# Two issuing engines for the last quarter's transfers: half on SyncE, half on ScalarE, in an eight-core attention kernel

## The chip, the cores and the metric

One Trainium2 chip, eight cores, one image of the batch on each; the cores share nothing while they run. The metric is the device time of one execution in microseconds, taken by the slowest core. Before the change it was 524.66 us, the median of three runs (523.67 to 524.79).

## The reference

The input is (8, 512, 32, 32): per image 512 channels by 1024 pixels. Two attention layers follow each other. Layer 0 normalises in groups first; layer 1 takes its input as it is. Cut to what matters:

```python
# layer 0
xn = group_norm(x2, gn_w, gn_b)                       # 32 groups of 16 channels
qkv = einsum('oc,bct->bot', qkv_w, xn) + qkv_b        # 8 heads of 64
weight = softmax(einsum('bct,bcs->bts', q * s, k * s))
h = einsum('bts,bcs->bct', weight, v)
out = (x2 + einsum('oc,bct->bot', proj_w, h) + proj_b) / sqrt(2)
# layer 1
qkv = xr @ w_qkv + b_qkv
attn = softmax(einsum('bihd,bjhd->bijh', q, k) * scale)
out = einsum('bijh,bjhd->bihd', attn, v) @ w_proj + b_proj
return out + x
```

## The kernel before, in words

Everything is kept in SBUF. The residual stream is `acc` (four chunks of 128 channels by 1024 pixels), and `xs` holds its rounded part and the remainder, since every projection is done as three float32r products. The heads go in four pairs. A layer has 32 steps (`STEPS`), eight for each pair: in one step TensorE makes the scores of 128 query pixels for both heads of the pair (`scores`, L318), VectorE their maxima (L524), ScalarE the exponentials with the row sums (`exps`, L410), GpSimd scales them (L694), and VectorE transposes them in 32 x 32 blocks into `blocks` (`turn`, L538).

Such a transpose turns each block in its own place. To have keys on the partitions, the blocks must still move to other partitions, and that is done by DMA. Two steps make a **quarter** (256 query pixels of one pair); there are 16 quarters in a layer, numbered `g` = 0 to 31 over both. For each quarter SyncE (SP) issues 16 transfers in `shuffle(g)` (L239): from each of four groups `a` of 32 partitions to each of four groups `to`, 128 KB each, in pieces of 512 bytes, from `blocks[g % 3]` to `pt[g % 2]`. SP first waits for `blocks_ready` (raised by the quarter's last transpose) and, from `g` = 2 on, for `pt_used` to reach `g - 1` (raised by ScalarE in `keep_o`, L434, when the attention that read the buffer has ended). Every transfer adds 16 to `landed[g % 2]`. TensorE waits for all 16 of them in `attend` (L327) before the quarter's 32 attention matmuls (L331). SP then waits until the quarter before has landed (`moved`, L242 to L245) and frees its blocks for VectorE.

The result of a quarter's attention goes through ScalarE (`keep_o`: L435 rounds it, L436 keeps it whole), GpSimd's remainder (`rest_o`, L710), two output projections on TensorE (`project_out`, L346, six matmuls each) and VectorE's adds into `acc` (L548).

The order on each engine is written out by `schedule` and the lists below it. The end of a layer does not fit in the 32 steps, and is `TAIL` (projections of the first and second quarter of the last pair, and the third quarter's attention), `LATE` (the third's projections and the last quarter's attention) and `LAST` (its projections). In layer 0 the first projections of layer 1, `k` and `q` of pair 0 (`EARLY`), stand ahead of `LATE` and of `LAST`. They need `acc` finished, a half of the pixels at a time: ScalarE's `finish` (L451, four for a half), then VectorE's rounding (`split_hi`, L615) and the remainders, of two chunks on GpSimd (L699) and of two on VectorE (L620). In layer 1 `finish` makes the output, which SP stores (L254), eight stores of 256 KB.

ScalarE's order at a layer's end (L499 to L512) is: `keep_o` of the last pair's second quarter, four `finish` of half 0, `keep_o` of the third quarter, `k` of the next layer, `keep_o` of the last quarter, `q` of the next layer, four `finish` of half 1.

ScalarE also issues DMAs of its own: a step's weights (`load_stage`, L204, 128 rows of 2 KB), never at the end of a layer.

Of the kernel before, what the change touches and what calls it, by code (L numbers as in the profile page):

```python
# [19 lines left out]
QUAD = 32  # L20
# [7 lines left out]
QUARTERS = 4 * PAIRS  # L28
# [54 lines left out]
def build(nc, x, w, b, gn, pb, y):  # L83
# [6 lines left out]
    NB = T // QUAD  # L90
    assert D == 64 and KC == 4 and PAIRS == 4 and HALF == BANK and NC8 == 8

    with ExitStack() as ctx:  # L93
        def sb(name, shape, dt=F32):
            return ctx.enter_context(nc.sbuf_tensor(name, shape, dt))

        def sem(name):
            return ctx.enter_context(nc.semaphore(name))
# [11 lines left out]
        blocks = [sb(f"probs_blocks{i}", [P, NB, 2, 2, QUAD]) for i in range(3)]  # L110
        pt = [sb(f"probs_t{i}", [P, NC8, 4, 2, 2 * QUAD]) for i in range(2)]
# [29 lines left out]
        blocks_ready = sem("blocks_ready")  # L141
        blocks_free = sem("blocks_free")
        landed = [sem(f"landed{i}") for i in range(2)]
        pt_used = sem("pt_used")
# [38 lines left out]
        def first_w(n):  # L183

            return pt[0][:].rearrange("p c a h i -> p (c a h i)")[:, n * BANK:(n + 1) * BANK].rearrange("p (k m) -> p k m", k=KC)
# [7 lines left out]
        def passes(layer):  # L193

            used = [found for found in WEIGHTS if found[1] < PAIRS or layer + 1 < LAYERS]
            return [(len(WEIGHTS) * layer + n, *found) for n, found in enumerate(used)]
# [3 lines left out]
        def load_stage(queue, n):  # L200

            found = [(kind, g) for m, kind, g in every_pass if m == n]
            for kind, g in found:
                queue.dma_start(stage[n % 2][:].rearrange("p k m -> p (k m)"), w[g, :, KINDS.index(kind), :]).then_inc(stage_ready[n % 2], 16)  # L204

        def landings(g):

            return 16 * 16 * (g // 2 + 1)

        def quarter_cols(quarter):  # L210

            return slice(quarter * 256, (quarter + 1) * 256)
# [3 lines left out]
        @block.sync  # L216
        def _(sp):

            for c in range(KC):
                for half in range(2):  # L220
                    sp.dma_start(acc[:, c, halves[half]], x[c * P:(c + 1) * P, halves[half]]).then_inc(acc_ready[c], 16)
            for n, (kind, pair) in enumerate(FIRST_W):
                sp.dma_start(first_w(n).rearrange("p k m -> p (k m)"), w[pair, :, KINDS.index(kind), :]).then_inc(w_first[n], 16)
            sp.dma_start(bias[:], b.rearrange("t p j -> p t j")).then_inc(params, 16)
            sp.dma_start(gnw[:], gn[0]).then_inc(params, 16)
            sp.dma_start(gnb[:], gn[1]).then_inc(params, 16)
            sp.dma_start(obias[:], pb.rearrange("l p c -> p l c")).then_inc(params, 16)
            for n in range(2):
                load_stage(sp, n)

            def shuffle(g):

                sp.wait_ge(blocks_ready, 1).then_inc(blocks_ready, -1)
                if g > 1:

                    sp.wait_ge(pt_used, g - 1)
                for a in range(4):
                    for to in range(4):
                        sp.dma_start(pt[g % 2][to * QUAD:(to + 1) * QUAD, :, a, :, :].rearrange("p c h i -> p c (h i)"),  # L239
                                     blocks[g % 3][a * QUAD:(a + 1) * QUAD, to:NB:4, :, :, :].rearrange("p j h b i -> p j (h b i)")).then_inc(landed[g % 2], 16)  # L240

            def moved(g):  # L242

                sp.wait_ge(landed[g % 2], landings(g))
                sp.sem_inc(blocks_free, 1)  # L245

            for g in range(LAYERS * QUARTERS):
                shuffle(g)
                if g > 0:
                    moved(g - 1)  # L250
            for half in range(2):
                for c in range(KC):
                    sp.wait_ge(out_ready, 1).then_inc(out_ready, -1)
                    sp.dma_start(y[c * P:(c + 1) * P, halves[half]], acc[:, c, halves[half]]).then_inc(stored, 16)  # L254
            sp.wait_ge(stored, 2 * KC * 16)
# [141 lines left out]
        def _(act):  # L397
# [8 lines left out]
            def exps(layer, u):  # L406

                n = 2 * layer * STEPS + u
                act.wait_ge(max_ready, 1).then_inc(max_ready, -1)  # L409
                nc.scalar.activation(probs[u % 3][:], ps_s[n % SLOTS][:], ACT.Exp, bias=neg_max[:, u % 2:u % 2 + 1],  # L410
                                     accum_out=row_sum[:, u % 2:u % 2 + 1]).then_inc(exp_done, 1)

            def keep_qk(layer, key):

                kind, pair, half = key
                n = bank[layer, key]
                act.wait_ge(to_act, 1).then_inc(to_act, -1)
                nc.scalar.activation((qs if kind == "q" else ks)[:, pair % 2, halves[half]], ps_m[n][:], ACT.Identity, bias=bias_at(layer, pair, "qk".index(kind)),
                                     scale=SCALE if kind == "q" else 1.0).then_inc(small_free[n], 1)

            def keep_v(layer, key):

                _, two, i = key
                n = bank[layer, key]
                act.wait_ge(to_act, 1).then_inc(to_act, -1)
                nc.scalar.activation(vst[:, 2 * two:2 * two + 2, 2 * i:2 * i + 2, :].rearrange("p r c m -> p c r m"),
                                     ps_m[n][:].rearrange("p (c r m) -> p c r m", c=2, r=2), ACT.Copy).then_inc(small_free[n], 1)

            def keep_o(layer, key):

                _, p, quarter = key
                n = bank[layer, key]
                act.wait_ge(to_act, 1).then_inc(to_act, -1)  # L433
                act.sem_inc(pt_used, 1)  # L434
                nc.scalar.activation(o_hi[:, quarter % 2, :], ps_m[n][:, 0:256], ACT.Identity, bias=bias_at(layer, p, 2))  # L435
                own(nc.scalar.activation(o_sum[:, quarter % 2, :], ps_m[n][:, 0:256], ACT.Identity, bias=bias_at(layer, p, 2)))  # L436
                act.sem_inc(small_free[n], 1)
                act.sem_inc(o_out, 1)

            def take(layer, key):  # L440
                if key[0] in "qk":
                    keep_qk(layer, key)
                elif key[0] == "v":
                    keep_v(layer, key)
                elif key[0] == "pv":
                    keep_o(layer, key)
# [15 lines left out]
            def next_stage(n):  # L462

                act.wait_ge(stage_used[n % 2], 1).then_inc(stage_used[n % 2], -1)
                load_stage(act, n + 2)
# [12 lines left out]
            for layer in range(LAYERS):  # L478
                for key in FRONT:
                    take(layer, key)  # L480
                before = []
                for step in range(STEPS):
                    inputs = [key for key in before if key[0] in "qkv"]
                    exps(layer, 2 * step)
                    for key in inputs[:1]:
                        take(layer, key)
                    exps(layer, 2 * step + 1)
                    for key in inputs[1:] + [key for key in before if key[0] == "pv"]:
                        take(layer, key)
                    for n, kind, pair, at in passes(layer):  # L490
                        if at + 1 == step:
                            next_stage(n)
                    for n, kind, pair, at in passes(layer):
                        if at == step:

                            act.wait_ge(stage_ready[n % 2], 16).then_inc(stage_ready[n % 2], -16)
                            round_w(kind, pair, stage[n % 2][:])
                    before = steps[layer][step]
                for key in before:  # L499
                    take(layer, key)  # L500
                for c in range(KC):
                    finish(layer, 0, c)
                for key in TAIL:
                    take(layer, key)
                if layer + 1 < LAYERS:
                    take(layer + 1, EARLY[0])
                for key in LATE:
                    take(layer, key)
                if layer + 1 < LAYERS:
                    take(layer + 1, EARLY[1])  # L510
                for c in range(KC):
                    finish(layer, 1, c)  # L512
# [285 lines left out]
```

## Time and profile before

| what | value |
|---|---|
| median of three runs | 524.66 us |
| the profiled execution | 525.33 us |
| its span on the slowest core (5) | 523.5 us |
| spans of the eight cores | 518.8 to 523.5 us |
| mean granted TensorE clock, core 5 | 0.966 |
| TensorE matmuls busy | 453.4 us (87%) |
| VectorE busy | 375.9 us (72%) |
| GpSimd busy | 317.9 us (61%) |
| ScalarE busy | 245.3 us (47%) |
| DMA queue of SP (q1) | 72.93 MB, 67.3% of the 16 engines' span |
| DMA queue of ScalarE (q10) | 6.82 MB, 7.3% |

Times are microseconds from the start of the span. PE is TensorE's matmuls and PEld its weight loads, DVE is VectorE, ACT ScalarE, POOL GpSimd and SP SyncE; a "q" behind the name is the engine's sequencer, which waits, signals and issues DMAs. The share of busy time is a mean over the whole program, while the change acts at two places of some twenty microseconds each: the ends of the two layers. So the timeline of those stretches is what to read, and in it which wait ends last. The granted clock is the share of full speed that TensorE was allowed in a stretch.

### The profile page before, as it was taken

How to read it: one execution, taken by the hardware profiler on the slowest of the kernel's cores; microseconds unless marked ns; L12 is line 12 of the kernel's file. 1: busy time of each engine (PE TensorE's matmuls, PEld its weight loads, DVE VectorE, ACT ScalarE, POOL GpSimd, SP SyncE). 2: the span in 40 equal slices, each digit the busy share in tenths (PEclk: the TensorE clock that was granted, in tenths of full speed). 3: DMA queues.
4: the chain of work that ended last, by engine and by line, in shares of the span. 5: the costliest groups of instructions: out<-in, count | busy, mean ns of one | idle time of the engine just before them, and what ended most of it. 6: DMA issues, size and time to landing. Idle time of an engine off the chain costs nothing. (4 is left out here: it accounts for less than half of the span.)

```text
span 523.5 us, 8392 instructions; the slowest of 8 cores (518.8 to 523.5 us)
## 1 busy us (share of the span) xinstructions
PE 453.4 (87%) x2692; PEld 291.6 (56%) x2692; DVE 375.9 (72%) x496; ACT 245.3 (47%) x425; POOL 317.9 (61%) x209
## 2 busy tenths in 40 slices
PE   0297999999999998887889899999999999887763
PEld 0174777656555564444567567755666655443542
DVE  4652775689988989988534676688899898889511
ACT  0523564555555565544223565455545545445122
POOL 0531675687877788877222576587877867677300
PEclk9999999999999999998899999999999999989777
DMA  8400079689998999999820069598898787787782
GB/s 194 88 1 1 20 167 207 130 164 208 204 189 183 182 198 205 168 227 223 175 53 2 20 121 208 124 182 203 185 211 183 176 186 176 169 181 176 163 202 80
DMA packets 147820, 80.29 MB, mean 153 GB/s; under 512 B 10560, under 2 KB 141632, under 8 KB 147776
## 3 DMA queue, kind: packets, MB, share of 16 engines
q1 hardware_dynamic: 144032, 72.93, 67.3%
q10 hardware_dynamic: 3744, 6.82, 7.3%
q8 instruction: 22, 0.36, 0.3%
q14 instruction: 22, 0.18, 0.2%
HBM read 10.51 MB, written 2.10 MB: 24 GB/s over the span
## 5 line engine op out<-in xcount | busy, mean ns | idle before, releaser
L694 POOL TENSOR_TENSOR probs<-probs,row_inv 128x1024 f32<-128x1024 f32 x128 | 242.0, 1893 | 130.9 <-POOLq L693 72.0
L410 ACT ACTIVATE probs<-ps_scores,neg_max 128x1024 f32<-128x1024 f32 x128 | 142.8, 1116 | 148.8 <-ACTq L409 148.1
L524 DVE TENSOR_REDUCE neg_max<-ps_scores 128x1 f32<-128x1024 f32 x128 | 154.9, 1211 | 80.2 <-DVEq L523 80.2
L538 DVE STREAM_TRANSPOSE probs_blocks<-probs 128x1024 f32<-128x1024 f32 x128 | 156.9, 1226 | 10.0 <-POOL probs L694 9.7
L318 PE MATMUL ps_scores<-k_heads,q_heads 64*128 64x512 f32 x512 | 129.9, 626 | 18.3 <-ACT probs L410 16.6
L331 PE MATMUL ps_small<-probs_t,v_pixels 128*64 128x256 f32 x1024 | 124.1, 397 | 2.8 <-PEq L264 2.8
L331 PEld LDWEIGHTS ps_small<-probs_t,v_pixels 128*64 128x64 f32 x1024 | 74.8, 143 | 42.4 <-issue 9.3
L318 PEld LDWEIGHTS ps_scores<-k_heads,q_heads 64*128 64x128 f32 x512 | 44.4, 187 | 71.0 <-issue 48.2
L346 PE MATMUL ps_small<-o_hi,w_o 128*128 128x256 f32 x256 | 64.5, 316 | 15.5 <-PEq L264 15.5
L346 PEld LDWEIGHTS ps_small<-o_hi,w_o 128*128 128x128 f32 x256 | 46.1, 200 | 56.2 <-issue 56.1
L548 DVE TENSOR_TENSOR acc<-ps_small,acc 128x512 f32<-128x512 f32 x64 | 42.3, 661 | 38.0 <-DVEq L546 37.9
L286 PE MATMUL ps_small<-xs,w_k 128*128 128x512 f32 x192 | 49.9, 411 | 10.0 <-PEq L285 8.5
L300 PEld LDWEIGHTS ps_small<-w_v,xs 128*128 128x128 f32 x384 | 47.6, 194 | 8.4 <-issue 8.2
L300 PE MATMUL ps_small<-w_v,xs 128*128 128x256 f32 x384 | 49.8, 288 | 0.0
L286 PE MATMUL ps_small<-xs,w_q 128*128 128x512 f32 x192 | 47.7, 400 | 0.6 <-PEq L264 0.4
L286 PEld LDWEIGHTS ps_small<-xs,w_k 128*128 128x128 f32 x192 | 36.4, 196 | 20.6 <-issue 13.4
L710 POOL TENSOR_TENSOR o_lo<-o_sum,o_hi 128x256 fp32r<-128x256 f32 x32 | 23.6, 738 | 37.8 <-POOLq L709 37.8
L286 PEld LDWEIGHTS ps_small<-xs,w_q 128*128 128x128 f32 x192 | 36.0, 192 | 10.1 <-issue 2.8
L346 PE MATMUL ps_small<-o_lo,w_o 128*128 128x256 f32 x128 | 37.5, 293 | 0.0
L435 ACT ACTIVATE o_hi<-ps_small,bias 128x256 fp32r<-128x256 f32 x32 | 15.0, 467 | 34.4 <-ACTq L433 34.4
L346 PEld LDWEIGHTS ps_small<-o_lo,w_o 128*128 128x128 f32 x128 | 25.8, 201 | 0.1
L410 ACT ACTIVATION_READ_ACCUMULATOR probs<-ps_scores,neg_max 128x1 f32 x128 | 24.6, 193 | 0.0
(55 smaller groups left out, 192.9 us busy)
## 6 DMA issues: line engine op xcount, KB each, us to landing
probs_t<-probs_blocks SPq DMA_DIRECT2D x512, 128.0 KB, 3.5
w_stage<-w ACTq DMA_DIRECT2D x26, 256.0 KB, 5.0
acc<-x SPq DMA_DIRECT2D x8, 256.0 KB, 6.1
y<-acc SPq DMA_DIRECT2D x8, 256.0 KB, 3.0
probs_t<-w SPq DMA_DIRECT2D x4, 256.0 KB, 9.1
w_stage<-w SPq DMA_DIRECT2D x2, 256.0 KB, 6.2
bias<-b SPq DMA_DIRECT2D x1, 12.0 KB, 7.9
gnw<-gn SPq DMA_DIRECT2D x1, 2.0 KB, 7.6
```

The lines of the kernel that those rows point to most:

```text
L286: last = nc.tensor.matmul(out[:], wt[kind][:, wl, k, :], xs[:, xl, k, halves[half]], start=n == 0, stop=n == len(terms) - 1)
L300: last = nc.tensor.matmul(out[:, i * 256:(i + 1) * 256], xs[:, xl, k, pixels], wv[:, wl, k, :], start=m == 0, stop=m == len(terms) - 1)
L318: last = nc.tensor.matmul(ps_s[(first + h) % SLOTS][:, halves[half]], qs[rows, p % 2, qb * P:(qb + 1) * P], ks[rows, p % 2, halves[half]], ...
L331: last = nc.tensor.matmul(out[h * D:(h + 1) * D, 0:256], vst[:, p, c, h * D:(h + 1) * D], pt[quarter % 2][:, c, :, h, :].rearrange("p a (b ...
L346: last = nc.tensor.matmul(out[:, i * 256:(i + 1) * 256], wo[p % 2][:, wl, 2 * part + i, :], o[:, quarter % 2, :], start=n == 0, stop=n == 2)
L410: nc.scalar.activation(probs[u % 3][:], ps_s[n % SLOTS][:], ACT.Exp, bias=neg_max[:, u % 2:u % 2 + 1], accum_out=row_sum[:, u % 2:u % 2 + ...
L435: nc.scalar.activation(o_hi[:, quarter % 2, :], ps_m[n][:, 0:256], ACT.Identity, bias=bias_at(layer, p, 2))
L524: nc.vector.tensor_reduce(neg_max[:, u % 2:u % 2 + 1], ps_s[(2 * layer * STEPS + u) % SLOTS][:], AX_X, ALU.max, negate=True).then_inc(max_ ...
L538: done = nc.vector.transpose(blocks[g % 3][:, :, u % 2, u // 2 % 2, :], probs[u % 3][:].rearrange("p (j i) -> p j i", i=QUAD))
L548: add = nc.vector.tensor_tensor(at, ps_m[n][:].rearrange("p (c q) -> p c q", c=2), at, ALU.add)
L694: nc.gpsimd.tensor_tensor(probs[u % 3][:], probs[u % 3][:], row_inv[:, u % 8:u % 8 + 1].to_broadcast([P, T]), ALU.mult).then_inc(probs_rea ...
L710: nc.gpsimd.tensor_tensor(o_lo[:, quarter % 2, :], o_sum[:, quarter % 2, :], o_hi[:, quarter % 2, :].bitcast(F32), ALU.subtract).then_inc( ...
```

## The change

Of the 16 transfers of the last quarter of each layer (`g` = 15 and 31) SP issues those of the source groups 0 and 1, and ScalarE those of 2 and 3. ScalarE does so behind the `keep_o` of the second quarter of the last pair and ahead of the four `finish` of half 0, and waits for `blocks_ready` and `pt_used` itself. So that two engines can wait for `blocks_ready`, nobody takes it down any more, and each waits for the count of the quarter.

```diff
+        def move_blocks(queue, g, a):
+
+            for to in range(4):
+                queue.dma_start(pt[g % 2][to * QUAD:(to + 1) * QUAD, :, a, :, :].rearrange("p c h i -> p c (h i)"),
+                                blocks[g % 3][a * QUAD:(a + 1) * QUAD, to:NB:4, :, :, :].rearrange("p j h b i -> p j (h b i)")).then_inc(landed[g % 2], 16)
...
             def shuffle(g):
 
-                sp.wait_ge(blocks_ready, 1).then_inc(blocks_ready, -1)
+                sp.wait_ge(blocks_ready, g + 1)
                 if g > 1:
 
                     sp.wait_ge(pt_used, g - 1)
-                for a in range(4):
-                    for to in range(4):
-                        sp.dma_start(...)
+                for a in range(2 if g % QUARTERS == QUARTERS - 1 else 4):
+                    move_blocks(sp, g, a)
...
                 for key in before:
                     take(layer, key)
+                last = QUARTERS * (layer + 1) - 1
+                act.wait_ge(blocks_ready, last + 1)
+                act.wait_ge(pt_used, last - 1)
+                for a in (2, 3):
+                    move_blocks(act, last, a)
                 for c in range(KC):
                     finish(layer, 0, c)
                 for key in TAIL:
```

## Rows read from the trace of the kernel before

**Rows 1.** Spans in us and mean granted clocks of two of the eight cores

```profile
core 0: 520.3 us, clock 0.969
...
core 5: 523.5 us, clock 0.966
```

**Rows 2.** Timeline of core 5, end of layer 0: start us, us, engine, line, operation

```profile
249.70 1.25 DVE L538 STREAM_TRANSPOSE probs_blocks<-probs 128x1024 f32<-128x1024 f32 x1 [0.61 <-POOL probs L694]
...
253.54 0.47 ACT L435 ACTIVATE o_hi<-ps_small,bias 128x256 fp32r<-128x256 f32 x1 [6.53 <-ACTq L433]
253.91 0.47 ACT L436 ACTIVATE o_sum<-ps_small,bias 128x256 f32<-128x256 f32 x1
254.73 0.72 POOL L710 TENSOR_TENSOR o_lo<-o_sum,o_hi 128x256 fp32r<-128x256 f32 x1 [5.07 <-POOLq L709]
257.91 2.93 ACT L451 ACTIVATE acc<-acc,obias,oscale 128x512 f32<-128x512 f32 x4 [3.53 <-ACTq L450]
259.72 2.83 POOL L699 TENSOR_TENSOR xs<-acc,xs 128x512 fp32r<-128x512 f32 x2 [4.27 <-POOLq L698]
261.44 0.97 PE L286 MATMUL ps_small<-xs,w_k 128*128 128x512 f32 x3
261.70 0.47 ACT L435 ACTIVATE o_hi<-ps_small,bias 128x256 fp32r<-128x256 f32 x1 [0.87 <-ACTq L433]
263.58 2.32 PE L286 MATMUL ps_small<-xs,w_k 128*128 128x512 f32 x9 [1.18 <-PEq L285]
267.73 3.67 PE L331 MATMUL ps_small<-probs_t,v_pixels 128*64 128x256 f32 x32
```

**Rows 3.** The 16 issues of layer 0's last quarter: ns min/median/max, first and last start

```profile
L239 SPq DMA_DIRECT2D probs_t<-probs_blocks x16: 586/605/612, 253.5 to 263.2; - x16
...
DMA to landing us min/median/max: 2.4/2.5/2.6
```

**Rows 4.** Timeline of core 5, end of layer 1

```profile
492.68 0.47 ACT L435 ACTIVATE o_hi<-ps_small,bias 128x256 fp32r<-128x256 f32 x1 [6.33 <-ACTq L433]
496.99 3.67 PE L331 MATMUL ps_small<-probs_t,v_pixels 128*64 128x256 f32 x32 [0.43 <-PEq L264]
497.06 2.93 ACT L451 ACTIVATE acc<-acc,obias,oscale 128x512 f32<-128x512 f32 x4 [3.54 <-ACTq L450]
500.85 0.47 ACT L435 ACTIVATE o_hi<-ps_small,bias 128x256 fp32r<-128x256 f32 x1 [0.87 <-ACTq L433]
503.07 0.36 PE L346 MATMUL ps_small<-o_hi,w_o 128*128 128x256 f32 x1 [2.41 <-PEq L264]
504.45 0.31 PE L346 MATMUL ps_small<-o_hi,w_o 128*128 128x256 f32 x1
506.75 5.95 PE L331 MATMUL ps_small<-probs_t,v_pixels 128*64 128x256 f32 x32 [1.99 <-PEq L264]
515.11 0.56 PE L346 MATMUL ps_small<-o_hi,w_o 128*128 128x256 f32 x1 [2.41 <-PEq L264]
517.60 0.41 PE L346 MATMUL ps_small<-o_hi,w_o 128*128 128x256 f32 x1
```

**Rows 5.** Issues of layer 1's last quarter: all 16, then the last one

```profile
L239 SPq DMA_DIRECT2D probs_t<-probs_blocks x16: 586/599/1457, 492.6 to 503.8; - x16
...
L239 SPq DMA_DIRECT2D probs_t<-probs_blocks x1: 602/602/602, 503.8 to 503.8; - x1
...
DMA to landing us min/median/max: 2.9/2.9/2.9
```

**Rows 6.** Issues of 128 rows of 2 KB: ScalarE's weights, SP's output

```profile
L204 ACTq DMA_DIRECT2D w_stage<-w x25: 339/339/351, 66.1 to 409.5; - x25
...
L254 SPq DMA_DIRECT2D y<-acc x8: 332/346/560, 504.6 to 521.0; - x8
```

**Rows 7.** Stretches of core 5 (two) and core 0 (one): busy, granted clock, DMA share, GB/s

```profile
500.60:504.60 4.00, 1.59 (x14) 1.48 (x12) 0.43 (x1) 0.84 (x2) 0.72 (x1) 1.00 0.80 172
506.80:511.00 4.20, 4.20 (x20) 2.62 (x22) 0.00 (x0) 0.00 (x0) 0.00 (x0) 0.50 0.69 175
...
506.80:509.30 2.50, 2.50 (x28) 1.95 (x24) 0.00 (x0) 0.00 (x0) 0.00 (x0) 1.00 0.91 243
```

**Rows 8.** Stretches of core 5, with a DMA backlog and without

```profile
241.00:244.00 3.00, 1.30 (x8) 0.77 (x6) 2.47 (x4) 1.92 (x5) 1.87 (x2) 1.00 1.22 222
...
259.00:262.00 3.00, 3.00 (x26) 2.15 (x23) 2.58 (x4) 2.13 (x4) 2.28 (x2) 1.00 0.90 204
```

More of the change, by code:

```diff
@@ L231, in shuffle @@
             def shuffle(g):
-                sp.wait_ge(blocks_ready, 1).then_inc(blocks_ready, -1)
+                sp.wait_ge(blocks_ready, g + 1)
                 if g > 1:
                     sp.wait_ge(pt_used, g - 1)
-                for a in range(4):
-                    for to in range(4):
-                        sp.dma_start(pt[g % 2][to * QUAD:(to + 1) * QUAD, :, a, :, :].rearrange("p c h i -> p c (h i)"),
-                                     blocks[g % 3][a * QUAD:(a + 1) * QUAD, to:NB:4, :, :, :].rearrange("p j h b i -> p j (h b i)")).then_inc(landed[g % 2], 16)
+                for a in range(2 if g % QUARTERS == QUARTERS - 1 else 4):
+                    move_blocks(sp, g, a)
             def moved(g):
```

## The prediction

> **What bounds the kernel now.** I read the spans and granted clocks of the cores first [rows 1]: the slowest core is 5, at 523.5 us, and core 0, with the same program, needs 3.2 us less. Then the timeline of core 5 in the only two places where the change acts: the end of layer 0 and the end of layer 1. Everywhere else the program's order is as before.
>
> At the end of layer 0 TensorE does the attention of the third quarter of the last pair (L331), then the first three matmuls of layer 1's `k` (L286), then stops for 1.18 us and goes on with the other nine at 263.58 [rows 2]. It waits there for layer 1's input: ScalarE's four `finish` operations (L451, from 257.91), the casts behind them and GpSimd's remainders (L699, from 259.72). The last quarter's own attention begins at 267.73. Its sixteen transfers were issued from 253.5 to 263.2 and land 2.5 us after their issue [rows 3], so the last is there at 263.2 + 2.4 = 265.6, about 2.1 us before TensorE comes to it. Here the transfers bind nothing, and ScalarE's `finish` does.
>
> At the end of layer 1 it is otherwise [rows 4]. TensorE ends the third quarter's attention at 496.99 + 3.67 = 500.66, waits 2.41 us for ScalarE and GpSimd, does the twelve matmuls of L346 from 503.07 to 504.76, and then stops for 1.99 us until 506.75. The last of the sixteen transfers, issued at 503.8, landed 2.9 us later, at 506.7 [rows 5]: this wait is on the landing. What follows (attention, keep, projection, add, finish, store) is one chain to the end of the span.
>
> **Term 1, the wait and the eight issues on ScalarE at the end of layer 0.** The two waits cost nothing: the last transpose ended at 249.70 + 1.25 = 250.95, and `pt_used` is raised by ScalarE itself just before L435 at 253.54 [rows 2]. The eight issues cost. SP's sixteen take (263.2 - 253.5) / 15 = 0.647 us each [rows 3]. No row shows ScalarE issue this shape. It issues the weight loads (128 rows of 2 KB) in 0.339 us, and SP issues the same-shaped rows of `y` in 0.332 at the least [rows 6]. Two queues, one price for one shape: so I take SP's 0.645 for ScalarE as well, with 0.34 as the lower bound and, if the queue pushes back, SP's longest issue in this stretch of the trace, 1.457 [rows 5], as the upper.
>
> ScalarE is free at 253.91 + 0.47 = 254.38, and the signal that it gives next starts GpSimd's L710 at 254.73 [rows 2]; the first issue stands at about 254.7. Eight by 0.645 is 5.2, so it ends at 259.9 and the first `finish` begins at about 260.0 in place of 257.91: the idle time of 3.53 us ahead of it hid the rest. That is **+2.1 us**. Queued behind are the four `finish`, and for them wait VectorE's casts, both remainders and TensorE's nine matmuls, which go from 263.58 to about 265.7. ScalarE's keep of the third quarter moves from 261.70 to the end of the four, 260.0 + 2.93 = 262.9, but its projection comes behind the nine matmuls (now 265.7 + 2.3 = 268.0) and is not late for it. From there on all of layer 1 hangs on TensorE's chain, and nothing takes the 2.1 back. The two transfers' halves, landed earlier, save nothing: there were already 2.1 us to spare.
>
> **Term 2, the clock there.** TensorE ran this stretch at the full granted clock. With the change it stands from about 261.5 to 263.2, does three matmuls, and stands again until 265.7: some 3.2 us idle in place of 1.2. At the end of layer 1, where it stood 2.41 us, worked 1.69 and stood again, the granted clock of core 5 was 1.00 from 500.60 to 504.60 and 0.50 from 506.80 to 511.00, and core 0, whose second wait was shorter, had 1.00 in its last attention [rows 7]. So a fall to half (from 2.4 to 1.2 GHz) can follow. Its price by rows: the last attention takes 5.95 us at half [rows 4] and 3.67 at full [rows 2], 2.3 more; bounds 0 and +2.3. Since before the change no such fall came here, I take **+0.8**.
>
> **Term 3, the end of layer 1.** SP issues eight of the sixteen, from 492.6 on, and ScalarE the others from about 492.68 + 1.2 = 493.9 to 499.1. The first `finish` moves from 497.06 to 499.2 (+2.1), the fourth ends at 502.1, and the keep of the third quarter goes from 500.85 to 502.15, +1.3. Through GpSimd's remainder this moves L346 from 503.07 to 504.4, its end from 504.76 to 506.1. The landing: one queue alone brought 204 GB/s at a DMA share of 0.90; with a backlog it brought 222 [rows 8]. 128 KB at 222 GB/s is 0.59 us, at 204 it is 0.64. So with two queues feeding the engines, the sixteen land from 495.5 on in 15 x 0.59 = 8.9, the last at 504.4. `y`'s first half, now issued from about 500, shares the engines with them and may add up to 1.5. Either way they are there by 506.1 at the latest, and the last attention starts at about 506.1, released now by ScalarE's late keep, in place of 506.75: **-0.65**. Bounds: -1.9 (ScalarE not late, landing early) and +1.5 (issues drawn out).
>
> The Trainium skill, in "DMA: Bandwidth & Descriptors", section "Issuing engines are not separate DMA queues", speaks against this change: transfers of different issuing engines run on the same 16 DMA engines, and issuing from several saves only the issue time. By that rule alone, with the landing left at 506.7, term 3 would be 0 and the sum 0.65 higher. The trace agrees in so far as the share was already 0.90 with one queue.
>
> **Term 4, the clock at the end.** TensorE's first idle time there grows from 2.41 to 3.7 us, the second (1.99) is gone. Cores with half clock in the last attention paid 2.3 there, and core 5 paid again in the last L346 (515.11 to 518.01 = 2.9, against 1.69) [rows 4]. With unbroken work behind the pause the half clock should end sooner, but it will catch L346, and cores that had escaped may not. Bounds -3.5 and +1.2; I take **-0.6** for the slowest core.
>
> **Removed and other.** SP's decrement of `blocks_ready` is gone; it cost nothing beside issues of 0.6 us. SP has eight issues fewer in each of the two groups, 5.2 us; it then frees blocks and issues `y` earlier, and nobody waits for either: `y`'s last four transfers are issued at the very end as before.
>
> **Sum:** +2.1 + 0.8 - 0.65 - 0.6 = **+1.65 us**. The profiled execution took 525.33 us (span 523.5 and 1.8 around it), 0.67 over the median of 524.66. On the profiled execution it would be 526.98; set on the median, **526.3 us**, slower by 0.3%. About 0.2% (1.05 us) is what a measurement of this kernel can tell from no change.
>
> **The rivals.**
> A. *The clock gives it back.* Term 2 is 0 and the slowest core keeps the full clock in its last attention: 2.1 - 0.65 - 2.3 = -0.85, or, with term 2 as taken, 0. That makes 523.8 to 524.7, within 0.2%. For it: cores 0 and 5 differ by 3.2 us through little else. Against it: the longer first pause. Chance 0.25.
> B. *Faster: an issue is cheap on ScalarE.* At 0.34 us each the eight end at 257.4, before the 257.91 at which `finish` begins anyway; nothing is late at either layer's end, and the last attention starts when L346 ends, 504.85 in place of 506.75: -1.9, so 522.8. It decides at (257.9 - 254.7) / 8 = 0.40 us for one issue. For it: ScalarE's 0.339. Against it: that was for half as many rows, and SP's own prices for both shapes differ in the same way. Chance 0.08.
> C. *The DMA engines bind.* Two queues of 512 B pieces land no faster than one, and `y`'s stores come between: the last attention starts at 506.75 or a little after. Sum +2.3 to +3.3: 527.0 to 528.0. For it: the share of 0.90. Against it: 222 GB/s under backlog. It is the page's rule above, made a mechanism. Chance 0.10.
> D. *The issues are drawn out.* Eight transfers a queue are handed over in 5.2 us and the engines need 9; if ScalarE's queue pushes back as SP's did at 1.457 us, eight take up to 11.7 and each end is late by up to 254.7 + 11.7 - 257.9 = 8.5: 529 to 540. Against it: the median of SP's issues is 0.60 in both groups [rows 3, 5]. Chance 0.05.
> That the change does nothing is ruled out, as both waits on ScalarE are already met and the issues are then made.
>
> **How the numbers follow.** The forecast, 526.3 with its own range of 525.7 to 527.8, has 0.52. The range reaches from A's lower side, 524.0, to the forecast with term 2 at its bound and term 4 at nothing, 529.1 (524.66 + 2.1 + 2.3 + 0). Faster 0.08 (B), within 0.2% 0.25 (A), slower 0.67 (forecast, C, D).
>
> **What would show it.** Right: ScalarE's issues at 0.60 us each on its queue, eight ahead of L451; L451's first start about 6.4 us behind the keep's in place of 4.4 at both ends; the gap ahead of nine L286 matmuls over 1 us later; the last attention following L346 without a pause. Wrong: issues below 0.40 us; L451 as early as before; a wait on the landing ahead of the last attention that has not shrunk; or a granted clock of 1.00 through both ends on every core.

## The result, and the profile after

The changed kernel is slower: 1.0233 of the kernel before, 95% interval [1.0202, 1.0265], at 535.69 to 537.24 us. Some executions of either kernel fall into a slower state, in which the cores of one die or of both show a lower granted clock (two of this kernel's did, at 557.01 and 601.59); they are left out of every ratio here. Measured once more on another chip it was 1.0172, [1.0152, 1.0193]. The changed kernel took the same time there, 535.05 to 536.68, and the kernel before was slower, 527.3 in place of 524.7. The forecast was 526.3 in a range of 524.0 to 529.1: the sign was right, the size was not.

The profiled execution took 537.24 us and its slowest core, 0, spans 535.5. First the timeline of core 0 at the end of layer 0, ScalarE, TensorE and GpSimd (lines are shifted: L439 was L435, L455 was L451, L290 was L286, L335 was L331, L708 was L699); it answers to [rows 2].

```profile
254.24 0.47 ACT L439 ACTIVATE o_hi<-ps_small,bias 128x256 fp32r<-128x256 f32 x1 [6.65 <-ACTq L437]
254.61 0.47 ACT L440 ACTIVATE o_sum<-ps_small,bias 128x256 f32<-128x256 f32 x1
255.38 6.85 ACTq L213 DMA_DIRECT2D probs_t<-probs_blocks  x8
262.36 2.93 ACT L455 ACTIVATE acc<-acc,obias,oscale 128x512 f32<-128x512 f32 x4 [7.28 <-ACTq L454]
265.19 0.45 ACT L439 ACTIVATE o_hi<-ps_small,bias 128x256 fp32r<-128x256 f32 x1
...
265.33 0.94 PE L290 MATMUL ps_small<-xs,w_k 128*128 128x512 f32 x3 [3.12 <-PEq L289]
268.50 4.18 PE L290 MATMUL ps_small<-xs,w_k 128*128 128x512 f32 x9 [2.23 <-PEq L289]
...
274.70 1.52 PE L335 MATMUL ps_small<-probs_t,v_pixels 128*64 128x256 f32 x12
```

The "keep" below is `keep_o` of the last pair's second quarter, from which everything is counted (L439 at 254.24; before, L435 at 253.54). The first issue stands 1.1 us behind it, as forecast. The eight issues then last 6.85 us and not 5.2, so the first `finish` begins 8.1 us behind the keep in place of 4.4: 3.7 late, not 2.1. The nine matmuls begin at 14.3 in place of 10.0, so 4.2 late, and take 4.18 us in place of 2.32. The last attention starts at 20.5 in place of 14.2, 6.3 us late: 4.2 from the later start of the nine matmuls, 1.9 from their length, 0.2 behind them.

The issues of that quarter, ScalarE's eight and SP's eight, ns min/median/max, and their times to landing (compare [rows 3]):

```profile
L213 ACTq DMA_DIRECT2D probs_t<-probs_blocks x8: 632/864/1062, 255.4 to 261.3; - x8
...
DMA to landing us min/median/max: 2.7/4.2/4.6
...
L213 SPq DMA_DIRECT2D probs_t<-probs_blocks x8: 585/700/987, 254.2 to 259.6; - x8
...
DMA to landing us min/median/max: 2.4/4.1/4.8
```

Both queues' issues are drawn out, from 0.60 to medians of 0.86 and 0.70, and a transfer lands up to 4.8 us behind its issue, where with one queue it was 2.4 to 2.6 at this end. In order of time, the first five issues of the two queues overlap each other and still take 0.59 to 0.74 us; the eleven later ones, whose transfers land 3.8 to 4.8 us after their issue, take 0.62 to 1.06. Two queues issuing at once is therefore not by itself what draws an issue out. SP's issue of 1.457 us before the change [rows 5] came with no other queue issuing, its transfer landing 3.3 us later. That issues wait for transfers that have not landed fits these numbers; no run isolates it. Then stretches of core 0 (length; busy us and count of PE, PEld, DVE, ACT, POOL; granted clock; DMA share; GB/s), to set beside [rows 7, 8] and this one of core 5 before, over its nine matmuls:

```profile
262.00:268.00 6.00, 4.57 (x26) 3.42 (x26) 3.31 (x5) 1.23 (x3) 1.68 (x2) 1.00 0.47 107
```

Core 0, changed kernel:

```profile
258.00:261.00 3.00, 2.57 (x25) 2.01 (x26) 0.93 (x2) 0.00 (x0) 0.00 (x0) 1.00 1.09 256
...
266.50:273.00 6.50, 4.50 (x12) 3.66 (x13) 2.46 (x3) 0.20 (x1) 1.31 (x2) 0.50 0.00 0
...
297.20:300.60 3.40, 3.08 (x8) 1.18 (x8) 0.23 (x2) 1.91 (x5) 1.89 (x1) 0.50 0.00 0
471.30:474.70 3.40, 3.40 (x14) 1.70 (x12) 3.38 (x6) 2.28 (x4) 2.50 (x3) 0.51 0.85 198
...
515.60:522.40 6.80, 5.79 (x26) 4.36 (x28) 1.38 (x2) 0.00 (x0) 0.71 (x1) 0.50 0.15 54
```

In the first row two queues move 256 GB/s, where [rows 8] have 204 with one and 222 with one and a backlog. Over the whole quarter the gain is smaller: from the first landing to the last, one transfer lands every 0.59 us, where before one was issued every 0.645. The second row is the half clock behind TensorE's two waits, where before the clock was 1.00. The third and fourth are two further stretches at half clock, later in layer 1. Such stretches are not new: before the change four of the eight cores had one at 290 to 292, and all had some between 458 and 491. And the end of layer 1 on core 0 (answering to [rows 4]):

```profile
503.51 0.47 ACT L439 ACTIVATE o_hi<-ps_small,bias 128x256 fp32r<-128x256 f32 x1 [6.73 <-ACTq L437]
504.68 6.77 ACTq L213 DMA_DIRECT2D probs_t<-probs_blocks  x8
511.59 2.92 ACT L455 ACTIVATE acc<-acc,obias,oscale 128x512 f32<-128x512 f32 x4 [7.24 <-ACTq L454]
514.42 0.45 ACT L439 ACTIVATE o_hi<-ps_small,bias 128x256 fp32r<-128x256 f32 x1
...
516.61 0.55 PE L350 MATMUL ps_small<-o_hi,w_o 128*128 128x256 f32 x1 [5.10 <-PEq L268]
...
519.10 0.41 PE L350 MATMUL ps_small<-o_hi,w_o 128*128 128x256 f32 x1
519.44 5.14 PE L335 MATMUL ps_small<-probs_t,v_pixels 128*64 128x256 f32 x32
```

ScalarE's issues there:

```profile
L213 ACTq DMA_DIRECT2D probs_t<-probs_blocks x8: 632/891/937, 504.7 to 510.5; - x8
...
DMA to landing us min/median/max: 2.6/4.2/4.6
```

Here the transfers did land earlier, the last of them 11.2 us behind the keep (510.5 + 4.2 - 503.5; before, 12.7 to 14.0 on the eight cores). It helped nothing: TensorE's wait for the third quarter's remainder grew from 2.41 to 5.10 us, the twelve projections behind it took 2.9 us in place of 1.7 at the half clock of the last row above, and the last attention starts 15.9 us behind the keep, where before it was 12.8 to 14.1, with no wait for the landing left.

Where the 12.0 us between the slowest cores went (core 5 before, core 0 after; differences of starts in their two timelines):

| piece | before | after | difference |
|---|---|---|---|
| start to layer 0's second-quarter keep | 253.5 | 254.2 | +0.7 |
| from there to layer 0's last attention | 14.2 | 20.5 | +6.3 |
| from there to layer 1's keep | 224.9 | 228.8 | +3.9 |
| from there to the end | 30.8 | 32.0 | +1.2 |

The first piece lies ahead of everything that the change touches: before the change it is 251.9 to 253.5 on the eight cores, after it 251.1 to 254.2.

The third piece is not the same on all cores: six of the eight have 225.7 to 225.8 (before, 224.9 to 226.7), and only cores 0 and 2, whose clock fell at 297.2 and at 295.5, have 228.8. It goes with the time that the core spent at half clock within it, in the traces of all the kernels of this document: 224.8 to 225.8 us where that was 10 us, 226.7 to 227.5 where it was 14, 228.6 to 228.9 where it was 17. (Two cores of the change's second profile, at 228.6 with 10, had a clock of 0.81 for 23 us besides.) Core 5 before had 10, cores 0 and 2 after had 17.

### The profile page after: what moved, and what is told of

It is laid out like the page before. It is cut to its first block and busy times, and to the rows that moved or that the text cites. A ratio compares the mean times of both kernels' runs of the same rounds, so it can differ in the third digit from the quotient of the medians.

```text
span 535.5 us, 8392 instructions; the slowest of 8 cores (528.0 to 535.5 us)
## 1 busy us (share of the span) xinstructions
PE 458.8 (86%) x2692; PEld 293.4 (55%) x2692; DVE 376.4 (70%) x496; ACT 244.9 (46%) x425; POOL 317.3 (59%) x209
## 5 line engine op out<-in xcount | busy, mean ns | idle before, releaser
L322 PE MATMUL ps_scores<-k_heads,q_heads 64*128 64x512 f32 x512 | 135.2, 649 | 18.3 <-ACT probs L414 16.6
L335 PE MATMUL ps_small<-probs_t,v_pixels 128*64 128x256 f32 x1024 | 123.9, 397 | 1.0 <-PEq L268 0.8
L335 PEld LDWEIGHTS ps_small<-probs_t,v_pixels 128*64 128x64 f32 x1024 | 74.8, 143 | 40.4 <-issue 7.9
L322 PEld LDWEIGHTS ps_scores<-k_heads,q_heads 64*128 64x128 f32 x512 | 46.0, 193 | 73.0 <-issue 50.1
L350 PE MATMUL ps_small<-o_hi,w_o 128*128 128x256 f32 x256 | 65.0, 319 | 18.2 <-PEq L268 18.2
L290 PE MATMUL ps_small<-xs,w_k 128*128 128x512 f32 x192 | 51.5, 420 | 14.5 <-PEq L289 12.6
L290 PEld LDWEIGHTS ps_small<-xs,w_k 128*128 128x128 f32 x192 | 37.6, 203 | 25.5 <-issue 17.9
L290 PE MATMUL ps_small<-xs,w_q 128*128 128x512 f32 x192 | 46.7, 393 | 0.6 <-PEq L268 0.6
L290 PEld LDWEIGHTS ps_small<-xs,w_q 128*128 128x128 f32 x192 | 35.1, 188 | 9.8 <-issue 2.8
L439 ACT ACTIVATE o_hi<-ps_small,bias 128x256 fp32r<-128x256 f32 x32 | 14.9, 466 | 31.8 <-ACTq L437 31.8
```

The costliest lines, as they stand in the source:

```text
L290: last = nc.tensor.matmul(out[:], wt[kind][:, wl, k, :], xs[:, xl, k, halves[half]], start=n == 0, stop=n == len(terms) - 1)
L322: last = nc.tensor.matmul(ps_s[(first + h) % SLOTS][:, halves[half]], qs[rows, p % 2, qb * P:(qb + 1) * P], ks[rows, p % 2, halves[half]], ...
L335: last = nc.tensor.matmul(out[h * D:(h + 1) * D, 0:256], vst[:, p, c, h * D:(h + 1) * D], pt[quarter % 2][:, c, :, h, :].rearrange("p a (b ...
L350: last = nc.tensor.matmul(out[:, i * 256:(i + 1) * 256], wo[p % 2][:, wl, 2 * part + i, :], o[:, quarter % 2, :], start=n == 0, stop=n == 2)
```

## The experiments

Each ratio is to the kernel before, run on the same chip beside it (its median there 526.1 to 527.3 us). The offsets are read off each core's timeline: microseconds from the start of the second quarter's keep, lowest and highest of eight cores. The times in the expectations were worked out on the first measurement's 524.66 us, and the kernel before took 1.5 to 2.7 us more on these chips, so each time is compared here as a ratio to 524.66.

| kernel | `finish`, layer 0 | last attention, layer 0 | last attention, layer 1 | ratio [95%] |
|---|---|---|---|---|
| before | 4.4 | 14.2 | 12.8 to 14.1 | |
| the change | 8.1 to 8.4 | 19.8 to 20.5 | 15.8 to 16.1 | 1.0233 [1.0202, 1.0265] |
| again, other chip | 8.0 to 8.2 | 19.8 to 20.2 | 15.7 to 16.1 | 1.0172 [1.0152, 1.0193] |
| layer 0 alone | 7.9 to 8.3 | 19.9 to 20.5 | 12.7 to 13.3 | 1.0093 [1.0067, 1.0120] |
| layer 1 alone | 4.4 | 14.2 | 15.8 to 16.1 | 1.0025 [0.9995, 1.0056] |
| ScalarE busy, SP issues all | 7.9 | 19.7 to 20.3 | 15.7 to 15.8 | 1.0139 [1.0071, 1.0208] |
| one after the other | 6.6 to 6.7 | 18.2 to 19.3 | 15.6 to 16.1 | one execution, 535.5 us |
| waits filled | 8.2 to 8.3 | 18.4 to 18.6 | 16.1 to 17.0 | 1.0141 [1.0116, 1.0165] |
| behind finish | 4.4 | 15.3 to 15.5 | 18.6 to 19.5 | 1.0122 [1.0102, 1.0143] |
| four of sixteen | 4.4 | 14.2 | 12.3 to 13.1 | 0.9953 [0.9930, 0.9975] |
| four, layer 1 alone | 4.4 | 14.2 | 12.3 to 13.1 | 0.9953 [0.9938, 0.9968] |
| four, end filled | 4.4 to 4.6 | 14.2 (two: 16.2, 16.5) | 12.3 to 12.4 | 0.9933 [0.9917, 0.9949] |
| four in layer 1, filled | 4.4 | 14.2 to 14.3 | 12.3 to 12.4 | 0.9925 [0.9910, 0.9941] |

**Layer 0 alone, layer 1 alone.**

```diff
-                for a in range(2 if g % QUARTERS == QUARTERS - 1 else 4):
+                for a in range(2 if g == QUARTERS - 1 else 4):        # the other: 2 * QUARTERS - 1
...
+                if layer == 0:                                        # the other: layer == 1
+                    last = QUARTERS * (layer + 1) - 1
...
```

> Only layer 0's last quarter is split; layer 1's sixteen transfers are all SP's again. Theory I (ScalarE's eight issues take 0.83 us each in place of the 0.645 that I had taken, which makes the four finish 3.7 us late, and the longer wait of TensorE halves its granted clock for some microseconds behind it): nearly all of the 12 us comes from this end, since layer 1 hangs on it. The last attention of layer 0 starts 20 us behind the second quarter's keep in place of 14.2, and the time is 531 to 535 us. Rival II (the loss is made at the end of layer 1, where the last attention now waits for ScalarE's late keep): at most 526.5 us. Rival III (the split raises cost in both places about alike): 530 to 531.

> Only layer 1's last quarter is split. Theory I: the tail alone pays, +0.5 to +2 us (the last attention starts 15.9 to 16.1 us behind the keep in place of 12.8 to 14.1, partly given back by an earlier end of the half clock): 525 to 527. Rival II: 530 or more. Rival III: 530 to 531.

Layer 0 alone costs 0.93%, with an interval of 0.67 to 1.20. Rival II (at most 0.35%) falls. Theory I's 531 to 535 us are 1.2 to 2.0%, which the interval only touches at its upper end, and rival III's 1.0 to 1.2% lie inside it. Layer 1 alone costs 0.25%, an interval that touches no change and excludes rival III. So more of the loss is made at the end of layer 0, but not nearly all of it, as theory I had it: about 5 us. The new way of counting `blocks_ready` is in all these kernels, and in "layer 1 alone" the end of layer 0 is at 4.4 and 14.2 as before, so it costs nothing there. The two add to 1.2%, and both together gave 1.7 to 2.3%. The profiles show why for one part. With layer 0 alone, the stretch from layer 1's keep to the end took 26.9 to 28.1 us; with layer 1 alone, 31.1 to 32.0, and with both, 31.3 to 32.0. Before it was 26.8 to 30.8, and the cores that came last had the most. The split in layer 1 thus costs some 4 us against a tail that runs well, and only 1 against the tail that the slowest core had before. Why tails with the split in layer 0 alone all ran well was not tried. The granted clock fell at other places of the work when the work was shifted: the last attention took 3.7 to 4.6 us with layer 0 alone and 4.4 to 5.1 with layer 1 alone, where before it took 3.7 to 6.3.

**ScalarE busy, SP issues all.** SP issues all sixteen. ScalarE copies `probs0` into itself, which is work that the reference does not have.

```diff
-                for a in (2, 3):
-                    move_blocks(act, last, a)
+                for width in (T, T, T, T, T, HALF):
+                    own(nc.scalar.activation(probs[0][:, 0:width], probs[0][:, 0:width], ACT.Identity))
```

> SP issues all sixteen as before the change. ScalarE does six useless copies of probs0 into itself in the place of its eight issues, about as long (some 6.7 us), behind the same two waits. Theory I (only ScalarE's time counts): L451 starts about 8.0 us behind the keep in place of 4.4, as in the changed kernel, layer 0's last attention at 20, and the time is 534 to 538 us as with the change. Rival IV (the DMA traffic of two queues makes the loss): 525 to 529.

Timeline of its core 1 at the end of layer 0:

```profile
255.02 6.51 ACT L509 ACTIVATE probs<-probs 128x1024 f32<-128x1024 f32 x6 [0.31 <-ACTq L408]
261.73 2.93 ACT L455 ACTIVATE acc<-acc,obias,oscale 128x512 f32<-128x512 f32 x4 [0.20 <-ACTq L454]
...
264.71 1.31 PE L290 MATMUL ps_small<-xs,w_k 128*128 128x512 f32 x3 [2.83 <-PEq L289]
267.87 4.17 PE L290 MATMUL ps_small<-xs,w_k 128*128 128x512 f32 x9 [1.85 <-PEq L289]
...
273.87 1.30 PE L335 MATMUL ps_small<-probs_t,v_pixels 128*64 128x256 f32 x10
```

No transfer changed its queue, and the picture at both layers' ends is that of the change: `finish` at 7.9, nine matmuls in 4.17 us, the last attention at 20 and, in layer 1, at 15.7. The time cannot decide: 1.0139 with an interval of 1.0071 to 1.0208, against 1.018 to 1.025 for theory I and 1.001 to 1.008 for rival IV. The offsets do: a ScalarE that is busy in this place delays both ends as the change does, without the second queue. Whether all of the change's loss is in that is not shown, as this kernel's ratio is the lower one and its interval is wide.

**One after the other.** SP issues its eight when ScalarE's have landed.

```diff
+                if g % QUARTERS == QUARTERS - 1:
+
+                    sp.wait_ge(landed[g % 2], landings(g) - 8 * 16)
```

> The changed kernel, but SP issues its eight of the last quarter only when ScalarE's eight have landed, so ScalarE's queue is alone. Theory V (an issue costs ScalarE 0.60 us as it costs SP, and the 0.83 of the changed kernel is the push-back of DMA engines that two queues feed): ScalarE's issues take 0.59 to 0.62 us, L451 starts 6.3 to 6.6 us behind the keep. Rival VI (ScalarE's issues are slower of themselves): 0.75 us or more each, L451 at 7.5 or later. The time is of no use: layer 1's last landing comes about 5 us later.

Issues of ScalarE on its core 2, layer 0:

```profile
L213 ACTq DMA_DIRECT2D probs_t<-probs_blocks x8: 625/641/723, 255.2 to 260.0; - x8
...
DMA to landing us min/median/max: 2.4/2.4/2.4
```

With its queue alone an issue takes 0.64 us at the median, a little over the 0.59 to 0.62 expected, and `finish` begins at 6.6 to 6.7. From start to start it is 0.68 us ((259.96 - 255.20) / 7), where in the change's profile it was 0.85 ((261.30 - 255.38) / 7) and the forecast had 0.645. So 0.17 us comes with the two queues feeding the same engines, and rival VI falls. The run also shows what the forecast's own price would have done: with `finish` 2.2 to 2.3 us late, the last attention of layer 0 was still 4.0 to 5.1 late, where the forecast's terms 1 and 2 have 2.9. Its nine matmuls, behind waits of 1.7 and 2.2 us, took 4.18 us on cores 0 and 2.

**TensorE's waits filled.** `fill(n)` is n matmuls of the constant averager, 128 columns, into a score bank that is free (work that the reference does not have). Each stands as two rows in the trace, so that 13 are shown as x26.

```diff
+                    if fresh and layer == 1 and half == 0 and n == 0:
+
+                        pe.wait_ge(exp_done, 2 * STEPS)
+                        fill(13)
+                    if fresh and layer == 1 and half == 0 and n == 3:
+
+                        fill(8)
```

> The changed kernel with 13 and 8 useless matmuls (128 columns of the averager, into a score bank that is free) in TensorE's two waits for layer 1's input at the end of layer 0. Theory I (of the 6 us by which the last attention of layer 0 is late, 3.7 are ScalarE's issues and 2.3 the half clock behind TensorE's waits): granted clock 1.00 in this stretch, last attention of layer 0 at 17.7 to 18.2 us behind the keep in place of 20, and 2 to 4 us less than the changed kernel in all: 1.012 to 1.019 of the kernel before. Rival VII (the clock has no part in it; remainders and casts are late by more than finish is): last attention at 20 as before, 1.02 or more.

Core 1's timeline (L280 is the filling, L302 the `k` matmuls) and its granted clock:

```profile
260.80 3.17 PE L280 MATMUL ps_scores<-averager 128*128 128x128 f32 x26
264.02 0.93 PE L302 MATMUL ps_small<-xs,w_k 128*128 128x512 f32 x3
264.80 1.95 PE L280 MATMUL ps_scores<-averager 128*128 128x128 f32 x16
267.20 2.29 PE L302 MATMUL ps_small<-xs,w_k 128*128 128x512 f32 x9 [0.46 <-PEq L301]
...
261.00:272.00 11.00, 10.23 (x72) 8.92 (x73) 6.51 (x8) 4.35 (x7) 3.43 (x3) 1.00 0.23 44
```

The same stretch of the changed kernel beside it (core 2):

```profile
261.00:272.00 11.00, 6.06 (x18) 4.41 (x19) 5.45 (x7) 4.33 (x7) 3.42 (x3) 0.69 0.25 47
```

The nine matmuls start 267.20 - 252.89 = 14.3 us behind the keep with the filling as without, and take 2.29 us in place of 4.18. That is the clock's price there, shown by itself: 1.9 us. The last attention came at 18.4 to 18.6, a little later than the 17.7 to 18.2 expected. The whole gained about 2 us (533.97 to 534.80 against 535.05 to 536.68, the intervals of the ratios just overlapping), the low end of what was expected. Seven of the eight cores had a fall to half some 30 us later, at 292 to 296, where in the change's two profiles only two cores and one had such a fall at 293 to 297: a part went there.

**Behind finish.** The whole inserted block stands below the four `finish`.

```diff
                 for c in range(KC):
                     finish(layer, 0, c)
+                last = QUARTERS * (layer + 1) - 1
+                ...
+                    move_blocks(act, last, a)
                 for key in TAIL:
```

> The changed kernel with ScalarE's eight issues moved behind the four finish of half 0 (and ahead of the third quarter's keep) in both layers. Theory I (what counts is what is queued behind the issues on ScalarE): L451 starts at 4.4 us behind the keep again and TensorE's matmuls for k are on time; now the third quarter's keep is late, 12.3 to 12.8 in place of 8.2, so the last attention of layer 0 starts at 16.2 to 17.5 in place of 14.2 (20 in the changed kernel), that of layer 1 at 16.5 to 17.5. Time 1.006 to 1.015 of the kernel before. Rival IV (the split itself costs, wherever it stands): 1.016 or more.

Layer 0's end loses 1.2 us in place of 6, less than expected; layer 1's loses 5.5 (the mean start of the last attention on the eight cores went from 13.5 to 19.0), more than expected. On core 7 the issues at the end of layer 1 were these:

```profile
L213 ACTq DMA_DIRECT2D probs_t<-probs_blocks x8: 618/846/1691, 500.1 to 507.8; - x8
```

They stretch to 1.69 us: now they stand among SP's stores of `y`, whose own issues stretch to 1.50. The time lies between the theory's bounds and under the rival's. What is queued behind the issues decides which end is late.

**Four of sixteen.** ScalarE issues group 3 alone, SP the other three.

```diff
-                for a in range(2 if g % QUARTERS == QUARTERS - 1 else 4):
+                for a in range(3 if g % QUARTERS == QUARTERS - 1 else 4):
...
-                for a in (2, 3):
-                    move_blocks(act, last, a)
+                move_blocks(act, last, 3)
```

> ScalarE issues four of the sixteen in each layer in place of eight, SP twelve. Theory I: four issues of 0.65 to 0.83 us are 2.6 to 3.3 us, which ScalarE's idle time of 3.5 us ahead of the finish (less 0.4 for the signals) just about hides: L451 starts at most 0.3 us late in place of 3.7, layer 0's last attention starts at 14.2 to 14.6, and in layer 1 the landing comes some 2 us earlier, so the last attention starts 1 us earlier or more: 522.5 to 525.5. Rival IV (the harm is in two queues feeding the DMA engines at once, whatever ScalarE does): about half of the loss stays, 529 to 532.

Core 4, the slowest, at the end of layer 1:

```profile
494.26 2.94 ACTq L213 DMA_DIRECT2D probs_t<-probs_blocks  x4
497.48 2.93 ACT L455 ACTIVATE acc<-acc,obias,oscale 128x512 f32<-128x512 f32 x4 [3.56 <-ACTq L454]
501.27 0.47 ACT L439 ACTIVATE o_hi<-ps_small,bias 128x256 fp32r<-128x256 f32 x1 [0.86 <-ACTq L437]
...
505.43 5.14 PE L335 MATMUL ps_small<-probs_t,v_pixels 128*64 128x256 f32 x32 [0.27 <-PEq L268]
```

Four issues end at 497.2, ahead of the 497.48 at which `finish` would begin anyway: idle time of ScalarE pays for them. The last transfer lands 11.3 us behind the keep in place of 12.7 to 14.0, and TensorE goes on to the last attention 0.27 us behind its projections, where core 5 had waited 1.99 before the change. This version is faster than both kernels, 0.9953. As a ratio that is at the lower edge of what theory I expected (0.996 to 1.002), and far from rival IV.

**Four in layer 1 alone.** The same with `g == 2 * QUARTERS - 1` and `if layer == 1`.

> ScalarE issues four of the sixteen, in layer 1 alone; layer 0 is as before the change. Theory I (the four issues are hidden at both ends, and only the end of layer 1 waits for the landing): the same as the run with four in both layers, 0.993 to 0.998 of the kernel before; L451 4.4 us behind the keep in both layers, last attention of layer 1 at 12.3 to 12.8 in place of 12.8 to 14.1. Rival (part of the gain came from layer 0): 0.999 or more.

The same ratio within the intervals (on another chip; that the four digits agree is chance). No gain is seen to come from layer 0: only at the end of layer 1 was the landing waited for.

**Four, and the end filled.** Ten matmuls of the averager each ahead of the waits for the third and the last quarter's remainder in layer 1 (in `project_out`, part 0), with four transfers on ScalarE in both layers, then in layer 1 alone.

```diff
+                if layer == 1 and p == PAIRS - 1 and quarter >= 2 and part == 0:
+
+                    pe.wait_ge(exp_done, 4 * STEPS)
+                    fill(10)
```

> Four of sixteen on ScalarE in both layers, and ten useless matmuls in each of the two waits of TensorE for the remainder of the attention at the end of layer 1 (ahead of the third and of the last quarter's projections). Theory I (the last attention and projections run at half clock on most cores because TensorE waited ahead of them): granted clock 1.00 to the last projection, the last attention takes 3.7 us in place of 4 to 5.2, the last twelve L346 matmuls 1.7 in place of up to 2.9, and 1 to 3 us less than with four alone: 0.989 to 0.995 of the kernel before. Rival (the clock falls whatever fills the waits): as four alone, 0.995 to 0.997.

> Four of sixteen on ScalarE in layer 1 alone, with the two waits at the end of layer 1 filled. In the run with four in both layers and the same filling, two cores had L451 0.2 us late in layer 0, a half clock behind it, and the last attention 2 us late; they are the reason that the slowest core gained little there. Theory I: without the split in layer 0 no core has that (last attention of layer 0 at 14.1 to 14.3 on all eight) and the time is 0.988 to 0.993. Rival (layer 0's half of it is harmless): the same 0.993 as with four in both.

The filled kernel's core 6, then the unfilled one's core 4, over the same stretch:

```profile
500.00:514.00 14.00, 13.18 (x110) 10.96 (x105) 2.07 (x3) 2.41 (x6) 1.45 (x2) 1.00 0.53 135
```

```profile
500.00:514.00 14.00, 8.91 (x63) 6.22 (x59) 1.38 (x2) 2.09 (x5) 1.44 (x2) 0.88 0.60 131
```

The clock stays at 1.00, and on all eight cores the last attention takes 3.67 us. In time it gave 0.2% (0.9933 against 0.9953 for four in layer 1 alone, unfilled, on the same chip), with intervals that overlap, so the gain of the filling is likely and not shown. In the profile of the first filled kernel two cores, 1 and 7, were late at the end of layer 0. Core 1:

```profile
252.92 3.36 ACTq L213 DMA_DIRECT2D probs_t<-probs_blocks  x4
256.41 2.93 ACT L464 ACTIVATE acc<-acc,obias,oscale 128x512 f32<-128x512 f32 x4 [3.79 <-ACTq L463]
...
262.57 3.83 PE L295 MATMUL ps_small<-xs,w_k 128*128 128x512 f32 x9 [1.93 <-PEq L294]
...
262.50:265.80 3.30, 3.23 (x8) 2.61 (x9) 0.53 (x1) 0.00 (x0) 0.00 (x0) 0.50 0.00 0
```

Its four issues took 0.82 us each, `finish` was 0.3 us late (0.2 on core 7), the wait ahead of the nine matmuls grew from 1.18 to 1.93, the clock fell to half, and the last attention came 2.3 us late (2.0 on core 7). With layer 0 left alone no core showed that (14.2 to 14.3), but neither did any core of the unfilled kernel with four in both layers (14.2), and the time, 0.9925, is no different from 0.9933 within the intervals. So the last question stays open: its expectation's upper end and the rival's value cannot be told apart.

## Why the prediction was wrong, point by point

- **What bounds the kernel** was right: ScalarE's `finish` at the end of layer 0, the landing at the end of layer 1. "Layer 0 alone" and "four in layer 1 alone" show both.
- **Term 1, the first step that failed.** The mechanism was right (eight issues between the keep and `finish`, and all of layer 1 behind them); the price of an issue, taken as 0.645 us from start to start, was 0.85. With no other queue issuing ScalarE pays 0.68 ("one after the other"), so the two queues' prices are nearly equal, and what was mis-sized is the same issue while SP's queue feeds the engines too. I had worked out in rival D that the issues hand over transfers faster than the engines take them, and gave it 0.05, at a far too high price of 1.457. The term was +2.1; measured, `finish` came 3.7 late and the nine matmuls 4.2. The 0.5 between the two is open: GpSimd's second remainder began 0.46 us behind the end of the first, where before it had followed at once.
- **Term 2** was mis-sized: +0.8 taken, 1.9 measured by "waits filled", near the bound of +2.3 that the rows gave. TensorE stood still for 5.4 us (3.12 and 2.23), not 3.2. I discounted it for the reason that no fall had come there before the change, which is no reason when the wait is the thing that changes. "One after the other" shows that this error does not hang on the price of an issue: a delay of 2.2 us became 4.0 to 5.1.
- **Term 3** had the wrong sign. The landing was forecast at 11.7 us behind the keep and came at 11.0 to 11.3, so that half was right, and rival C falls: its transfers land no faster than one queue's, at 12.7 to 14.0. The start of the last attention was forecast at 13.4 and came at 15.9: the late `finish` and the late keep carry the price of term 1 (the first projection stood at 13.1 in place of the forecast's 11.7), and the twelve projections then ran at half clock, 2.9 us in place of 1.7, which the term did not have. What the Trainium skill says in "DMA: Bandwidth & Descriptors", section "Issuing engines are not separate DMA queues", that a second issuer saves only issue time, is borne out in this: before the change every transfer of layer 0's last quarter landed 2.4 to 2.6 us behind its issue, so one queue's issues set the pace, 0.645 us each; with two the pace was (11.2 - 2.4) / 15 = 0.59, and the second queue brought that much and no more. The same section of the Trainium skill calls the issue time usually small beside the DMA itself; here it was the larger of the two, 0.645 against 0.59.
- **Term 4** came as taken between the slowest cores: from the start of the last attention to the end it was 30.8 - 14.1 = 16.7 us before and 32.0 - 15.9 = 16.1 after, -0.6. That the number agrees so well is luck, as the same stretch was 13.7 to 16.9 us on the eight cores before and 15.3 to 16.1 after.
- **Left out altogether**, and the largest single part, was what a shift does further on. Cores 0 and 2 spent 17 us of the middle of layer 1 at half clock, where core 5 before had spent 10, and paid 3.9 us more there than it. The metric is the slowest of eight cores, so one unlucky core is enough. That this time goes with the half clock is seen in the profiles; why the clock fell on these two cores no run isolates.
- **The parts of the miss**, between the slowest cores: 12.0 us against the sum's 1.65 leaves 10.4. Term 1 has 2.1 of it (4.2 in place of 2.1), term 2 1.3 (2.1 with the slower projections behind the nine matmuls, in place of 0.8), term 3 2.5 (+1.9 in place of -0.65), term 4 nothing, the middle of layer 1 3.9, and 0.7 was there before the change acts (each rounded by itself).
- **Rival B** (0.34 us an issue) and **rival A** (the clock gives it back) did not come. Rival D, with its 529 to 540, holds the result, and drawn-out issues are what happened. But its number came so near by other means: an issue cost 0.85 us and not 1.457, which puts term 1 alone at 1.6 above the forecast, and the rest is the clock.
- **Slips.** The range is said to start at A's lower side, 524.0, while A's own sum gives 523.8; 529 as D's lower end is not worked out. Neither matters to the result. Of the signs that were named, two came (the nine matmuls over 1 us later, the last attention without a pause) and two did not (issues at 0.60 us, `finish` at 6.4).

## What to carry to other kernels

An issuing instruction costs its engine time, and in a gap of known length one can count how many fit: four issues fit in ScalarE's 3.5 us, and the earlier landing gained 0.5%; eight did not, and lost 2%. Price an issue by a stretch in which the DMA engines are as loaded as they will be after the change, not by one with a queue to itself. And a wait that is lengthened on TensorE is to be charged twice, for itself and for the granted clock behind it, unless the rows show that the clock survived a wait of that length. Here a start 4.2 us later cost 1.9 us more at half clock.

## What was not expected of the hardware

- With both queues at work the issues of both slowed down, SP's from 0.605 to a median of 0.70 and ScalarE's to 0.86 (0.64 alone), while the time from issue to landing grew from 2.4 to as much as 4.8 us; beside stores of `y` an issue took up to 1.69.
- A delay of 0.2 to 0.3 us in `finish` was followed on two cores by a fall of TensorE's clock from 2.4 to 1.2 GHz and a delay of 2.0 to 2.3 us.
- Added matmuls in TensorE's waits kept the granted clock at 1.00 in both places where they were put.
